# Expert up products spread over the attention steps, silu by tanh

### What does this kernel compute?

```python
xn = layernorm(x)                                   # x: 2 x 1024 x 128
x + attention(xn) + ffn(xn)
# attention: 16 heads of 64, keys and values from a latent of 64, rope, causal softmax, output product
# ffn: combine = top 4 of 16 experts in 2 of 4 groups, by sigmoid scores (normalised, x 2.5)
up   = einsum('th,ehi->eti', xn, expert_up)         # 16 experts x 64
down = einsum('eti,eih->eth', silu(up), expert_down)
moe  = einsum('te,eth->th', combine, down)
ffn  = moe + silu(xn @ shared_up) @ shared_down     # shared: 256 wide
```

### What was edited?

The five pairs of up products leave the front. TensorE issues them at the end of half steps 3 (pair 0), 9 (pairs 1 and 2), 10 and 11, into banks 6 and 7. ScalarE copies each pair to `hid` with a factor 0.5 one half step later, and in steps 3, 5, 6, 7 and 8 makes tanh of it into a buffer `bent`. GpSimd makes `hid` = h + h * tanh(h), with h = up / 2, which is silu(up), in two passes, in steps 4, 6, 7, 8 and 9. The load of the up weights is issued last of the first batch of loads. The function warmed in the front is Exp, not Silu.

```diff
+UPS_AT = {3: (0,), 9: (1, 2), 10: (3,), 11: (4,)}
+HALF_AT = {4: (0,), 10: (1, 2), 11: (3,), 12: (4,)}
+TANH_AT = {3: 0, 5: 1, 6: 2, 7: 3, 8: 4}
+MAKE_AT = {4: 0, 6: 1, 7: 2, 8: 3, 9: 4}
+def up_bank(p):
+    return 7 if p in (2, 4) else 6
...
+        bent = [sb(f"bent{s}", [P, 2 * NQ]) for s in range(3)]
...
-            sp.dma_start(up[:], e_up).then_inc(in_up, 16)
             sp.dma_start(wk_sb[:, 0:4], wk[:, 0:4]).then_inc(in_wk[0], 16)
...
             sp.dma_start(wo_sb[:, 0:4], wo[:, 0:4]).then_inc(in_mix[0], 16)
+            sp.dma_start(up[:], e_up).then_inc(in_up, 16)
...
             turn_tokens(0, QT, KT // 2)
-            pe.wait_ge(in_up, 16)
-            expert_up(0)
             turn_tokens(OUT_BANK, QT + KT // 2, KT // 2)
...
             latents(0)
-            expert_up(1)
...
                 first_keys(z)
-                if z in (4, 6, 8):
-                    pe.wait_ge(silu_act, z // 2 - 1)
-                    expert_up(z // 2)
...
-                if u == 0:
-                    pe.wait_ge(silu_act, CH // 2)
...
                 if part == 0:
                     pe.wait_ge(in_down, 16)
                     pe.wait_ge(gated, ECH // 2)
+                    pe.wait_ge(hid_made, CH // 2)
...
                 for n, z in pieces_at(u, slot):
+                    if z == 0 and n >= 2:
+                        pe.wait_ge(up_act, (1, CH // 2)[n - 2])
                     project_piece(n, z)
+                for p in UPS_AT.get(2 * u + slot, ()):
+                    if p <= 1:
+                        pe.wait_ge(in_up, 16)
+                        pe.wait_ge(rope_dve, pieces_before(p + 2, 0))
+                    elif p >= 3:
+                        pe.wait_ge(up_act, p - 1)
+                    expert_up(p)
...
-            def hidden(p):
+            def half_up(p):
+
                 act.wait_ge(up_pe, p + 1)
-                nc.scalar.activation(hid[:, 2 * p:2 * p + 2, :].rearrange("p c n -> p (c n)"), ps[:, UP_BANK[p], :],
-                                     ACT.Silu).then_inc(silu_act, 1)
+                copy(hid[:, 2 * p:2 * p + 2, :].rearrange("p c n -> p (c n)"), ps[:, up_bank(p), :],
+                     0.5).then_inc(up_act, 1)
+
+            def bend(p):
+                act.wait_ge(up_act, p + 1)
+                if p >= 3:
+                    act.wait_ge(hid_made, p - 2)
+                nc.scalar.activation(bent[p % 3][:], hid[:, 2 * p:2 * p + 2, :].rearrange("p c n -> p (c n)"),
+                                     ACT.Tanh).then_inc(tanh_act, 1)
...
-            nc.scalar.activation(warm[:], warm[:], ACT.Silu)
+            nc.scalar.activation(warm[:], warm[:], ACT.Exp)
...
+                for p in HALF_AT.get(2 * u + slot, ()):
+                    half_up(p)
+                if slot == 1 and u in TANH_AT:
+                    bend(TANH_AT[u])
...
                 dve.wait_ge(spread_pe, p + 1)
+                dve.wait_ge(hid_made, p + 1)
...
+            def make_hidden(p):
+                pool.wait_ge(tanh_act, p + 1)
+                h = hid[:, 2 * p:2 * p + 2, :].rearrange("p c n -> p (c n)")
+                nc.gpsimd.tensor_tensor(bent[p % 3][:], bent[p % 3][:], h, ALU.mult).then_inc(pool_hid, 1)
+                pool.wait_ge(pool_hid, p + 1)
+                nc.gpsimd.tensor_tensor(h, h, bent[p % 3][:], ALU.add).then_inc(hid_made, 1)
...
+                if k in MAKE_AT:
+                    make_hidden(MAKE_AT[k])
```

More of the change, by code:

```diff
@@ L209, in block_kernel @@
             sem, "consts_made ln_var ln_std ln_done dve_own pool_own dve_routed pool_routed".split())
-        xT_pe, xT_act, gate_pe, gate_act, up_pe, silu_act = map(
-            sem, "xT_pe xT_act gate_pe gate_act up_pe silu_act".split())
+        xT_pe, xT_act, gate_pe, gate_act, up_pe, up_act, tanh_act, pool_hid, hid_made = map(
+            sem, "xT_pe xT_act gate_pe gate_act up_pe up_act tanh_act pool_hid hid_made".split())
         latT_pe, latT_act = map(sem, "latT_pe latT_act".split())
@@ L239, in block_kernel @@
         PART_Q, PART_A, PART_B = slice(0, QT), slice(QT, QT + KT // 2), slice(QT + KT // 2, QT + KT)
-        UP_BANK = (4, 1, 4, 1, 4)
         LAT_BANK, FIRST_BANK, ROWS_BANK = (3, 0), (PIECE_BANK, 2), (0, OUT_BANK)
@@ L352, in expert_up @@
                     c = 2 * p + i
-                    last = nc.tensor.matmul(ps[:, UP_BANK[p], i * NQ:(i + 1) * NQ], up[:, c * P:(c + 1) * P],
+                    last = nc.tensor.matmul(ps[:, up_bank(p), i * NQ:(i + 1) * NQ], up[:, c * P:(c + 1) * P],
                                             xT[:, 0:NQ], start=True, stop=True)
@@ L608, in _ @@
             copy_latents(1)
[L609 to L613, removed]
+            for g in range(2):
+                copy_rows(g)
             act.wait_ge(gate_pe, 1)
```

### What did one profiled run look like?

One profiled execution on the slowest core, in us unless ns is written; L12 is line 12 of the kernel. 1 busy time (PEld: TensorE's weight loads), 2 busy tenths in 40 slices (PEclk: granted clock), 3 DMA queues, 4 the chain that ended last, 5 costly groups with the idle time before them and its releaser, 6 DMA issues.

```text
span 116.4 us, 3327 instructions; the slowest of 8 cores (112.8 to 116.4 us)
## 1 busy us (share of the span) xinstructions
PE 97.1 (83%) x1326; PEld 61.5 (53%) x1326; DVE 82.7 (71%) x197; ACT 64.7 (56%) x153; POOL 32.0 (27%) x44
## 2 busy tenths in 40 slices
PE   5957998998897985979399999957989898959980
PEld 5725853665533351435087544425657765758860
DVE  0098906573876999999994899998599867943001
ACT  2214534326707457667669085759768997890310
POOL 6010046640125474074840336680000000000000
PEclk9998599999999999999958999995899999999999
DMA  0999986999130007627575344558647684787601
GB/s 17 268 280 347 250 292 142 213 296 295 60 83 13 0 6 183 154 72 177 135 189 121 88 94 115 136 160 190 151 97 185 135 205 119 176 223 193 176 0 45
DMA packets 13742, 17.68 MB, mean 152 GB/s; under 512 B 1824, under 2 KB 10912, under 8 KB 13728
## 3 DMA queue, kind: packets, MB, share of 16 engines
q1 hardware_dynamic: 13296, 17.12, 56.5%
q10 hardware_dynamic: 432, 0.37, 1.3%
HBM read 6.86 MB, written 0.13 MB: 60 GB/s over the span
## 4 chain that ended last, share of the span: by engine, by line
PE 34%; DVE 30%; issue 15%; ACT 9%; DMA 8%; SPq 2%; ACTq 0%; DVEq 0%
DVE prod_k L778 9%; DVE turned L804 8%; PE ps L443 7%; ACT prob L563 6%; PE ps L318 6%; PE ps L328 5%; PE ps L430 5%; PE ps L353 5%; DMA xin<-xq 4%; DMA probT<-turned 3%; DVE prob L795 3%; DVE prod L754 2%; SPq L278 2%; PE ps L302 1%; PE ps L486 1%
## 5 line engine op out<-in xcount | busy, mean ns | idle before, releaser
L621 ACT ACTIVATE prob<-prob,negmax 128x512 f32<-128x512 f32 (+7 forms) x32 | 24.6, 769 | 10.5 <-DVE negmax L795 10.5
L563 ACT ACTIVATE prob<-prob,rden 128x512 f32<-128x512 f32 (+7 forms) x32 | 23.1, 768 | 12.4 <-DVE rden L810 12.2
L795 DVE CUSTOM_DVE_ANT_0 prob<-ps,mask 128x512 f32<-128x512 f32 (+7 forms) x32 | 23.2, 749 | 5.4 <-PE ps L430 5.4
L443 PEld LDWEIGHTS ps<-probT,lat 128*64 128x64 f32 x480 | 19.6, 148 | 12.1 <-issue 9.7
L443 PE MATMUL ps<-probT,lat 128*64 128x64 f32 (+1 forms) x480 | 21.8, 248 | 5.0 <-ACT oT L563 4.8
L804 DVE STREAM_TRANSPOSE turned<-prob 128x1152 f32<-128x1152 f32 x16 | 22.0, 1372 | 2.6 <-ACT prob L563 2.6
L430 PE MATMUL ps<-kx,qx 64*32 64x384 f32 (+3 forms) x256 | 21.5, 447 | 0.6 <-ACT hid L588 0.5
L328 PE MATMUL ps<-latT,wk_sb 64*64 64x512 f32 (+1 forms) x160 | 17.6, 525 | 4.7 <-DVE prod L754 2.0
L430 PE MATMUL ps<-kx,qx_swap 64*32 64x256 f32 (+3 forms) x224 | 18.1, 428 | 0.0
L948 POOL TENSOR_TENSOR kx<-prod_k 128x1024 f32<-128x1024 f32 x6 | 14.3, 2377 | 11.3 <-DVE prod_k L778 11.3
L778 DVE TENSOR_TENSOR prod_k<-ps,rope_k 128x1024 f32<-128x1024 f32 x12 | 14.6, 1214 | 1.9 <-PE ps L328 1.9
(11 more groups left out here) (102 smaller groups left out, 100.1 us busy)
## 6 DMA issues: line engine op xcount, KB each, us to landing
probT<-turned SPq DMA_DIRECT2D x64, 144.0 KB, 2.8
rope_k<-c_rope_k SPq DMA_DIRECT2D x4, 256.0 KB, 9.3
qx_swap<-qx SPq DMA_DIRECT2D x8, 128.0 KB, 2.6
up<-e_up SPq DMA_DIRECT2D x1, 640.0 KB, 8.8
down<-e_down SPq DMA_DIRECT2D x1, 640.0 KB, 10.9
wq_sb<-wq SPq DMA_DIRECT2D x2, 256.0 KB, 7.9
wk_sb<-wk SPq DMA_DIRECT2D x2, 256.0 KB, 8.6
wo_sb<-wo SPq DMA_DIRECT2D x2, 256.0 KB, 6.2
```

The costliest lines, as they stand in the source:

```text
L443: return nc.tensor.matmul(ps[LAT * odd:LAT * (odd + 1), out_bank(u), 2 * CHUNK * first:2 * CHUNK * (first + count)], lat[:, TOKEN_BLOCKS.i ...
L563: return nc.scalar.activation(dst, src, ACT.Copy, scale=scale)
L621: nc.scalar.activation(score_sb(u, r), score_sb(u, r), ACT.Exp, bias=negmax[:, col:col + 1], scale=-1.0, accum_out=den[:, col:col + 1]).th ...
L795: nc.vector.tensor_tensor_reduce(score_sb(u, r), score_ps(u, r), score_mask(u, r), -HD ** -0.5, 3e38, ALU.add, ALU.min, accum_out=negmax[: ...
```

### How long did it take before?

| what | value |
|---|---|
| time, median of 3 runs | 119.36 us (117.6 to 119.8) |
| the profiled execution's own time | 118.27 us |
| its span, slowest core | 116.4 us (cores 112.8 to 116.4) |
| TensorE busy | 97.1 us, 83% |
| VectorE busy | 82.7 us, 71% |
| ScalarE busy | 64.7 us, 56% |
| GpSimd busy | 32.0 us, 27% |
| chain that ended last | PE 34%, DVE 30%, issue 15%, ACT 9%, DMA 8% |

### What happened to the run time?

Change in run time: +11.5%.

The changed kernel takes 131.53 us (median of 4 runs, 131.26 to 132.56) against 119.58 us before (median of 4, 117.6 to 120.04). The ratio is 1.1145, 95% interval 1.0743 to 1.1547. It is slower by some 12 us. The forecast was 117.3 us.

What follows compares the result with a forecast made beforehand. It took TensorE to run almost without a gap in the front and VectorE to be full up to about 56 us. Sum: 119.4 - 3.4 (front) + 1.7 (steps) - 0.4 (clock) = 117.3 us, range 115.0 to 119.9.

Steps and rivals of the forecast that it cites:

- a gap that holds perhaps half of their products: At 52 to 61 us, TensorE, busy 2.20 of 4.00 us, absorbs perhaps half of four moved pairs' 4.2 us.
- 1.7 us for all of the steps: Time given back in the attention steps for the moved TensorE and ScalarE work, before 0.4 us off for the clock.
- the first moved pair costs little: Up to about 56 us VectorE is full, so the first moved pair adds little; no separate size given.
- 0.4 us gained from a shorter dip of the clock: Around 52 to 61 us, TensorE's granted clock stays low for less time, taking 0.4 us off the 1.7.
- 3.4 us from the front: Front without up products: shorter rope stretch, earlier first rope product, no wait for the last silu; about 3.4 us saved.
- 2.6 were counted: First rope product to first scores shrinks from 8.5 to 5.9 us with VectorE as the limit, saving 2.6 us.
- The 0.8 us for an earlier first product: In the front, the first rope product starts about 0.8 us sooner, not 2.1, as ScalarE's copies have fixed order.
- ScalarE's new passes: In the steps, ScalarE trades five 0.6 us passes for ten of 0.6 to 0.7, three copies and a tanh in one.
- GpSimd's ten passes at nothing: GpSimd gets ten passes of about 1.3 us, 13 us, in time it has free; no term in the sum.
- The rival, that tanh and exp need a table load at each switch: Ten 1.3 us loads among the exponentials, ScalarE sets the steps, about 123 us; slower by over 2% had chance 0.15.

### Why was the prediction wrong?

The main cause, outright: the moved up products use the two PSUM banks of the key and query pieces, so TensorE must wait until ScalarE has emptied a bank before it may use it again, and ScalarE empties it only after divisions and exponentials that stand ahead in its list. On the slowest core TensorE stood idle for 1.90 us before the query products of quad 2 (the third group of four heads) and for 3.35 us before pair 3 of the up products, ran on at a granted clock of 0.54 to 0.60 of full speed, and held back the scores that VectorE needs. The changed kernel took 131.53 us, 12.0 us more than the kernel before. With only this coupling cut, and all work left in place, it took 124.45 us, 4.0 us more than the kernel before beside it (ratio 1.0345 in place of 1.1145). So about 8 of the 12 us are the coupling. With it cut for pair 0 alone the kernel took 128.73 us, and for the other four pairs alone 125.73 us.

Put in a row, each against the kernel before in the same comparison: 3.0 us less without any of the moved work; 1.6 us more with ScalarE's copies and tanh and GpSimd's passes; 4.0 us more with the up products in TensorE's list too; 12.0 us more with the waits between the two lists. These are differences of medians of runs that spread by 0.6 to 2.9 us.

Step by step:

- The forecast said that TensorE, busy 2.20 of 4.00 us where four of the five pairs would land, has a gap that holds perhaps half of their products, and it charged 1.7 us for all of the steps. This step failed. The share of busy time was read as free room. It was not asked what TensorE would wait for when it took up the new work. The diff adds four waits on ScalarE's copies to TensorE's list (before the query products of quads 2 and 3, before pairs 3 and 4), and the forecast priced none of them. The interval between the fifth and the sixth of VectorE's transposes (one for each attention step) went from 6.1 to 11.5 us, and to 6.7 with the coupling cut.
- It said that up to 56 us VectorE is full, and that the first moved pair costs little. Wrong. Pair 0 waits 1.56 us for a rope product that frees the bank and takes 1.1 us, and only then come the scores of step 3, which started at 39.91 before and at 42.52 after. Then the query products wait 1.90 us for the copy and take 3.69 us instead of 1.99. The interval between the first two transposes grew from 3.7 to 9.3 us. With the copy's wait cut it was 5.7 and without the products 3.7.
- It counted 0.4 us gained from a shorter dip of the clock. The reverse: TensorE, idle in new places, got longer stretches at 0.54 to 0.60, on the slowest core from 46 to 50 and from 66 to 74 us, and its mean granted clock fell from 0.956 to 0.908.
- It counted 3.4 us from the front. The sum was nearly right, its terms were not. Without any up products, tanh or GpSimd passes the kernel took 117.51 us against 120.47, so 3.0 us. From the first rope product to the first scores it gave 1.8 us (6.7 in place of 8.5), where 2.6 were counted: VectorE still waits 0.7 us for TensorE between the products, and the sum had none of these waits. The 0.8 us for an earlier first product didn't come: its mean start was 17.2 us before, 17.6 in the changed kernel and 17.1 without the moved work. No run places the other 1.2 us.
- It let ScalarE's new passes come out of the same 1.7 us, and put GpSimd's ten passes at nothing, as time that GpSimd has free. Too low. With the up products in the front and only tanh and the GpSimd passes in the steps the kernel took 122.32 us against 120.47. GpSimd did have the time, but VectorE operations stood still beside it: one of 0.17 us took 1.15 on every core, which is 1.0 us of the loss. In the changed kernel another, of 0.18 us, took 1.3 on five of the eight cores; its step is 1.1 to 1.2 us longer there, and TensorE's wait before pair 3 was 3.35 us there and 2.21 elsewhere.
- The rival, that tanh and exp need a table load at each switch (123 us), was not what made it slower. The trace after has two table loads in all, one for the square root and one for exp, and none in the steps. This agrees with the Trainium skill, "ScalarE: Activation LUTs", section "Table sets: the hidden batching unit", which lists tanh in exp's set.

The added waits could be read from the diff before any run. How long they would last could not: that took the trace of the changed kernel.

What stays open: tanh and GpSimd cost 1.9 us with the products and copies in the front, but 4.5 us lie between the kernel without any of the moved work (3.0 us under the kernel before) and the one with copies, tanh and GpSimd passes in the steps and no products (1.6 us over it). These last two kernels ran on different chips. The first figure also has the five half copies in the front, and the second has them in the steps, among ScalarE's exponentials; no run prices that. The VectorE operations held up beside GpSimd (1.0 us, and 1.1 on some cores), a tanh ahead of the copy of the experts' weights and a clock dip behind it (6.7 in place of 5.1 us in that step) are seen; that they are all of it was not shown. How much of the 8 us is the wait and how much the lower clock behind it was not separated by a run. The cores say something of the first wait: on cores 0, 1 and 6 of the changed kernel the query products kept the whole clock (1.99 us) and the interval was 7.6 us; on the slowest, with 3.69 us, it was 9.3; with the wait cut it was 5.7 on the slowest core. So there the wait is 1.9 us and the lower clock 1.7.

### What carries over to other kernels?

Before work is moved into an engine's idle time, list the waits that come with it, in both directions: whose list must reach which point before the engine may go on. A PSUM bank that one engine fills and another drains, between two uses by others, puts what stands ahead of the drain in the second engine's list onto the first one's path: here 1.90 and 3.35 us of waiting. Before the change TensorE's idle share stood next to a busy VectorE, as its scores were mostly ready when VectorE came to them (5.4 us of VectorE waiting for scores in the whole kernel, 12.2 after). Waits placed in front of the scores used up that lead and then moved every step behind. An idle engine can also hold up its neighbour when it is given work, as GpSimd did with VectorE.

### What did the runs show of the hardware?

A VectorE operation on two columns took 1.14 to 1.15 us instead of 0.17 while a GpSimd pass over two SBUF tiles was running, and ended within 0.03 us of it. This was so in the changed kernel, in the one with tanh and GpSimd alone and in the one without the products, and on all eight cores of each; in the kernels without the GpSimd passes it was 0.17. In the changed kernel:

```profile
85.73 1.14 DVE L886 TENSOR_SCALAR route<-route 128x2 f32<-128x2 f32 x1
```

```profile
85.56 1.28 POOL L1033 TENSOR_TENSOR bent<-bent,hid 128x512 f32<-128x512 f32 x1
```

By the Trainium skill, "SBUF — State Buffer", section "Who interferes with whom", VectorE and GpSimd share one pair of ports under an exclusive lock, a `tensor_scalar` on SBUF can take that pair, and the one that issues first blocks the other. The trace agrees: GpSimd started 0.17 us sooner, and VectorE was done when it was. How long the small operation takes is then set by what is left of the GpSimd pass. On a 128x32 operation that started within 0.02 us of such a pass it went either way: on five cores it took 1.31 or 1.32 us and the pass 1.27 to 1.29, on three it took 0.18 and the pass 1.34.

The second thing is that a short wait can bring the lower clock, and need not. With 1.88 to 1.90 us of idle time before them, the eight query passes took 1.99 or 2.00 us on three cores of the changed kernel (0, 1 and 6) and 2.58 to 3.67 us on four others (2, 3, 5 and 7); core 4 waited only 0.26 us and took 1.99. Before the change, and in the kernel with the wait cut, they took 1.99 or 2.00 us on all eight cores. So on some cores the wait cost up to 1.7 us behind it, and these runs don't show what decides on which.
